# The second probability chunk of a cross-attention, its low part cut into four pieces and its products ordered by key tile

### What does this kernel compute?

```python
scores = jnp.einsum('bqd,bkd->bqk', Q, K) * scale          # Q: 512 x 512, K: 8192 x 512
scores = jnp.where(mask, jnp.asarray(NEG, scores.dtype), scores)
attn = jax.nn.softmax(scores, axis=2)
out = jnp.einsum('bqk,bkd->bqd', attn, V)                  # V is K: the context
...
x = x + _L0_xattn_ref(_layernorm(x, axis=-1), ctx_1024, ctx_1024, _lenS2, _lenS2, L0_xattn_W, L0_xattn_b)
x = x + _L0_attn_ref(_layernorm(x, axis=-1), L0_attn_W_attn, L0_attn_W_proj)
x = x + _L0_ffn_ref(_layernorm(x, axis=-1), ...)
```

### What does the change do?

The low part of the second chunk (j = 1) is written by four instructions, one for each key tile, in place of one for all four. Each has its own signal; the last one raises the old semaphore. TensorE takes the products of this chunk key tile by key tile, over all four query tiles each time, and waits for one piece ahead of each key tile, in place of one wait for the whole and the order query tile by query tile. The number of matmuls and the elements written are the same.

```diff
@@ -287,6 +287,7 @@
         p_lo = sem("p_lo")
+        second_chunk_lo = sem("second_chunk_lo")
         o_ready = sem("o_ready")
@@ -1029,7 +1030,10 @@
             shift(1)
             piece_low(4)
             lo_part(N_VAL + 1)
-            p_low(1)
+            dve.wait_ge(p_hi, 2)
+            for k in range(CT):
+                nc.vector.tensor_tensor(pp[1][1][:, k, :], S[:, CT + k, :], pp[1][0][:, k, :],
+                                        ALU.subtract).then_inc(second_chunk_lo if k < CT - 1 else p_lo, 1)
             for j in range(1, KC):
                 if j + 1 < KC:
                     shift(j + 1)
@@ -1514,6 +1518,14 @@
                         last.then_inc(products, 1)
                     continue
+                if j == 1:
+                    for k in range(CT):
+                        pe.wait_ge(*((second_chunk_lo, k + 1) if k < CT - 1 else (p_lo, 2)))
+                        for q in range(QT):
+                            last = product(psum[:, 4 + q, :], [x_[:, k, q * P:(q + 1) * P] for x_ in pp[1]],
+                                           [x_[:, k, :] for x_ in w[u]], False, False)
+                        last.then_inc(products, 1)
+                    continue
                 pe.wait_ge(p_lo, j + 1)
```

### What does the profiler show before the change?

How to read it: one execution, slowest core, us unless ns; L and a number is a source line. 1 busy time by engine, 2 the same in 40 slices (tenths; PEclk the granted TensorE clock), 3 DMA queues, 4 the chain that set the end, 5 groups by cost and what they waited for, 6 DMA issues and landing times.

```text
span 837.4 us, 12933 instructions; the slowest of 8 cores (830.5 to 837.4 us)
## 1 busy us (share of the span) xinstructions
PE 792.8 (95%) x5362; PEld 495.3 (59%) x5362; DVE 603.9 (72%) x673; ACT 464.0 (55%) x643; POOL 182.7 (22%) x94
## 2 busy tenths in 40 slices
PE   6999999989999998789978899999999999999997
PEld 5544444444444443346556654555588888888886
DVE  5977777779768877548579988989667655765662
ACT  3211111136556787715479844657488766876772
POOL 0000000008976674601037700002420000000000
PEclk9999999999999999989999999999999999999999
DMA  6422222224275231221750000001064575457510
GB/s 175 167 100 101 101 101 101 101 101 139 104 212 192 88 125 71 101 70 63 192 161 3 2 2 1 1 1 51 31 220 169 185 252 166 157 182 252 175 79 13
DMA packets 18059, 94.34 MB, mean 113 GB/s; under 512 B 2384, under 2 KB 2896, under 8 KB 8272
## 3 DMA queue, kind: packets, MB, share of 16 engines
q1 hardware_dynamic: 18000, 93.50, 33.8%
HBM read 89.04 MB, written 0.26 MB: 107 GB/s over the span
## 4 chain that ended last, share of the span: by engine, by line
PE 71%; DVE 12%; ACT 9%; issue 4%; SPq 2%; DMA 1%; DVEq 0%; ACTq 0%
PE psum L1421 22%; PE psum L1423 22%; PE psum L1422 21%; SPq L477 2%; DVE A L1024 2%; DVE S L1019 2%; ACT A L626 2%; ACT A L684 2%; ACT S L610 1%; ACT S L616 1%; DVE A L1116 1%; PE psum L1446 1%; PE psum L1620 1%; PE psum L1821 1%; DVE S L1042 1%
## 5 line engine op out<-in xcount | busy, mean ns | idle before, releaser
L548 ACT ACTIVATE whi<-raw 128x2048 f16<-128x2048 f32 x52 | 99.2, 1907 | 196.2 <-PE psum L1423 160.6
L513 POOL TENSOR_TENSOR run_sum<-run_sum,S 128x512 f32<-128x512 f32 x64 | 113.3, 1770 | 236.1 <-ACT S L590 189.9
L895 DVE SCALAR_TENSOR_TENSOR wlo<-raw,whi 128x2048 f16<-128x2048 f32 x51 | 118.8, 2329 | 45.7 <-ACT whi L548 45.7
L1421 PE MATMUL psum<-whi,A 128*128 128x512 f16 x288 | 110.9, 385 | 14.2 <-DVE A L1024 11.5
L1422 PE MATMUL psum<-wlo,A 128*128 128x512 f16 x288 | 111.1, 386 | 0.0
L1423 PE MATMUL psum<-whi,A 128*128 128x512 f16 x288 | 110.8, 385 | 0.0
L1421 PE MATMUL psum<-A,whi 128*128 128x512 f16 (+1 forms) x272 | 99.7, 367 | 0.3 <-DVE A L924 0.3
L1422 PE MATMUL psum<-A,whi 128*128 128x512 f16 (+1 forms) x272 | 99.7, 366 | 0.0
L1423 PE MATMUL psum<-A,wlo 128*128 128x512 f16 (+1 forms) x272 | 99.7, 366 | 0.0
L1421 PE MATMUL psum<-S,whi 128*128 128x256 f16 (+1 forms) x304 | 84.6, 278 | 1.7 <-DVE S L924 1.7
L1421 PE MATMUL psum<-S,A 128*128 128x256 f16 (+1 forms) x416 | 83.5, 236 | 1.4 <-POOL A L526 1.0
(11 more groups left out here) (192 smaller groups left out, 1553.3 us busy)
## 6 DMA issues: line engine op xcount, KB each, us to landing
raw<-in_ctx_stream SPq DMA_DIRECT2D x31, 1024.0 KB, 5.8
raw<-in_first_stream SPq DMA_DIRECT2D x16, 1024.0 KB, 11.5
A<-in_first_stream SPq DMA_DIRECT2D x16, 1024.0 KB, 15.3
S<-in_second_stream SPq DMA_DIRECT2D x8, 1024.0 KB, 6.5
raw<-in_square_stream SPq DMA_DIRECT2D x5, 1024.0 KB, 5.7
S<-in_slot_embeds SPq DMA_DIRECT2D x4, 1024.0 KB, 9.6
S<-A SPq DMA_DIRECT2D x32, 128.0 KB, 2.4
A<-in_x SPq DMA_DIRECT2D x4, 256.0 KB, 6.1
```

The source lines that it names most:

```text
L513: nc.gpsimd.tensor_tensor(run_sum[:, :], run_sum[:, :], S[:, tile, :], ALU.add).then_inc(sum_kept, 1)
L548: nc.scalar.activation(flat(w[u][0]), raw[u], ACT.Copy, scale=1.0 if n == N_WQ else UP).then_inc(split_hi, 1)
L895: nc.vector.scalar_tensor_tensor(flat(w[u][1]), raw[u], UP, flat(w[u][0]), ALU.mult, ALU.subtract).then_inc(split_lo, 1)
L1421: nc.tensor.matmul(out_, lhs[0], rhs[0], start=start, stop=False)
```

### How fast was the old version?

| what | value |
| --- | --- |
| time, median of 2 runs | 863.75 us (863.15 to 864.35) |
| profiled execution, its own time | 839.17 us |
| profiled execution, span of the slowest core (core 2) | 837.4 us |
| spans of the 8 cores | 830.5 to 837.4 us |
| TensorE busy | 792.8 us (95%) |
| VectorE busy | 603.9 us (72%) |
| ScalarE busy | 464.0 us (55%) |
| GpSimd busy | 182.7 us (22%) |
| TensorE idle until L1024, 180 to 375 us | 11.5 us in 6 waits, the longest 5.5 us |
| of these before 205 us | 1.3 us in 1 wait |

### Did it help?

The kernel now needs 0.51% more time.

The change made the kernel slower by 0.5%. Measured together, the kernel before took 839.75 us (median of 10 runs) and the changed kernel 843.07 us (median of 11); the ratio is 1.0051, with a 95% interval of 1.0039 to 1.0062. The medians also take in slower runs (four of the kernel before, from 862.6 to 945.8 us, and two of the changed kernel, at 861.8 and 862.9 us, in which two of the eight cores had a granted clock near 0.96), while the ratio compares the others, whose medians are 838.7 and 843.0 us.

A forecast was written before the change was run, and what follows sets the result against it. The prediction took TensorE as busy in nearly the whole stretch of the chunks. A gain of about 1.2 us less 0.4 us for the pieces left 0.8 us, giving 863.0 us, range 861.0 to 865.3 us.

The forecast's parts named there:

- The wait of 1.34 us between the first and the second chunk goes: TensorE's only stop where the change acts, until the second chunk's low part is written; all 1.34 us was to vanish.
- by 198.8 us: End of the second chunk's first low-part piece on VectorE, ahead of TensorE finishing the first chunk at about 199.7 us.
- The third chunk's low part hangs on a serial chain with about 1.2 us to spare: Maximum subtracted, exponential, high part, low part, ending at 210.17 us, not shortened; limits the gain to about 1.2 us.
- The four pieces cost 0 to 1.5 us more than the one whole, taken as 0.4: VectorE's second-chunk low part: four at 1.22 us against 3.35; the addition moves the third chunk's chain back.
- the sum: Gain of about 1.2 us at the third chunk, less 0.4 us for the pieces, leaving 0.8 us.
- What is moved reaches the end, engine by engine: TensorE's products release ScalarE and VectorE again in each chunk, so the gain should reach the end, 0.1% of the time.
- The strongest way to the other side: Pieces take 1.22 us each, third chunk starts no earlier, neighbours shift a little: 864.5 us; no separate chance given.

### Why was the prediction wrong?

The prediction took the time as 863.0 us, 0.1% under the 863.75 us then known for the kernel before. In the runs compared, it was 843.0 against 838.7 us, 0.5% or some 4 us slower. The level of 863 us is another matter: what set it in the two runs known then is not shown. The direction was wrong for a reason that does not hang on it.

**The main cause.** Cut into four, the low part of the second chunk took VectorE 6.77 us in place of 3.35 us, because each of its instructions waits once for an addition of GpSimd, which sums up the exponentials in SBUF at the same time. With the additions held back until the pieces were written, the same four took 2.50 us, TensorE waited neither ahead of the second chunk nor ahead of the third, and the kernel was at 0.998 of the kernel before. With the order of the products changed alone it was at 0.999, with the pieces alone at 1.005. (These three ratios are of medians, at a lower granted clock, each to the kernel before at the same clock; a second measurement of the held pieces gave 0.9953, with an interval of 0.9902 to 1.0003.) The timelines of both engines in the changed kernel, on core 0, show how they take turns (start in us, duration in us, engine; DVE is VectorE with the pieces, POOL is GpSimd with its additions):

```profile
197.68 1.75 DVE L1035 TENSOR_TENSOR A<-S,A 128x512 f16<-128x512 f32 x1
199.02 1.54 POOL L514 TENSOR_TENSOR run_sum<-run_sum,S 128x512 f32<-128x512 f32 x1
...
199.35 1.75 DVE L1035 TENSOR_TENSOR A<-S,A 128x512 f16<-128x512 f32 x1
200.63 1.60 POOL L514 TENSOR_TENSOR run_sum<-run_sum,S 128x512 f32<-128x512 f32 x1
```

Pieces and additions both start 1.6 to 1.7 us apart, one of each by turns. A piece alone takes 0.685 us, so 1.07 us of its 1.75 is waiting, and one large instruction pays the same 1.07 us once (3.35 less 2.28 us). The Trainium skill, page "SBUF — State Buffer", section "Who interferes with whom", states that a VectorE instruction with two inputs in SBUF contends with a GpSimd instruction that reads SBUF, and that whichever comes second waits until the first has finished. The trace agrees: the pieces read `S` and `A`, both in SBUF, and pay; the subtraction of the maximum, 128x2048 elements as well, reads `S` and PSUM and takes 2.27 to 2.28 us before, after, and with GpSimd held back.

Point by point:

- *The wait of 1.34 us between the first and the second chunk goes.* Right: after, TensorE runs through on seven of eight cores; on core 5, which ended the first chunk early, 1.43 us are left of 3.03 us. The first piece was ready at 199.4 us, not by 198.8 us, but still in time.
- *The third chunk's low part hangs on a serial chain with about 1.2 us to spare.* Right. It was the step that should have set the sign, since what the pieces add beyond that room becomes a new wait.
- *The four pieces cost 0 to 1.5 us more than the one whole, taken as 0.4.* This is the step that failed. They cost 3.42 us more. The upper bound came from one instruction of this size that took 1.22 us beside GpSimd. It stood behind an instruction that reads PSUM, so GpSimd's addition was already partly over when it came (the addition ran from 192.54 us, the instruction began at 193.13 us); in a row of such instructions each meets a fresh addition and takes 1.75 us. The comparison of 3.35 us with the 2.27 us of an equally large instruction was in the trace of before and would have given the price of one turn: 1.08 us, and three turns more for four pieces.
- *With it the sum turned.* The chain (maximum, exponential, high part, low part of the third chunk) ended 3.2 us later, 1.1 us of that fell into the room, and the third chunk started 2.1 us later, where the prediction had it 0.8 us earlier.
- *What is moved reaches the end, engine by engine.* Right in kind: at the tenth chunk the cores were 2.1 us behind or more. But the clock was left out. Before, TensorE stood ahead of the second chunk for 1.3 to 1.6 us on seven cores and for 3.03 us on core 5, and kept the level of 2.4 GHz behind it on all. After, it stood ahead of the third for 2.3 to 3.6 us and fell to 1.2 GHz behind it on five of eight cores, which cost these a further 1.7 to 3.0 us (3.8 and 5.1 us at the tenth chunk, less 2.1 us). The runs compared are some 4 us up at the median, and the slowest core is what they measure.
- *The strongest way to the other side: the pieces run at 1.22 us each, and the third chunk starts no earlier, 864.5 us.* Slow pieces that push the third chunk back are what came, but they took 1.75 us each, the third chunk started later and not as before, and the fall of the clock was not in it.

That the 2.1 us and the fall of the clock together make the measured 0.5% is read from the cores of the two profiles, one of each kernel. No experiment took the fall of the clock away alone.

### What carries over to other kernels?

Before cutting a VectorE instruction with two SBUF inputs into pieces, look at what GpSimd does in the same stretch: here, with additions that read SBUF one after another, each piece paid 1.07 us for an addition of 1.28 us, and the finer the cut, the more was paid (3.35, 4.50 and 6.77 us for one, two and four pieces). Compare an instruction's duration with that of an equal one that reads PSUM, or that runs while GpSimd is idle; the difference is the price of one turn. A wait removed ahead of one chunk is only worth the room that the next chunk's chain has, and a wait can cost more than its length, since here the clock fell behind it on some cores, and the slowest core is what counts.

### What did the runs show of the hardware?

- GpSimd's additions were also stretched: 1.28 us is the median of one, but in the changed kernel one took 3.20 us next to an instruction of VectorE of 3.36 us, and 1.54 to 1.60 us by turns with the pieces. Both engines lose.
- Behind nearly the same wait of TensorE (3.47 to 3.49 us) the granted clock was 0.57 over 212 to 220 us on cores 0 and 2 and 1.00 on cores 1, 3 and 6. Counted from the first product, the first two started the tenth chunk 2.9 us after the other three.
- The length of a wait alone does not tell whether the clock falls: it fell behind a wait of 2.27 us (core 4 of the changed kernel, 0.79 over 212 to 220 us, with matmuls 0.43 us apart in a part of it) and did not behind one of 3.03 us (core 5 of the kernel before, 1.00).
- In the profiles of the six experiments the granted clock also had a value of 0.81, with the matmuls 0.262 us apart; on the slowest core of the one with two pieces it was 0.81 in every window from 198 to 300 us.
